# Scattering routed token rows with two indirect stores in flight, counted by two semaphores

### What is the reference?

```
x1  = x + L0(x, cond)                       # (x + x @ (base + A_b B_b^T)), added to x
shared = silu(x1 @ w1) * (x1 @ w3) @ w2
s   = sigmoid(concat(x1, t_emb) @ router_W);  topk_idx = top_k(s + bias, 2)
y_e = gelu(x1 @ W1e[e]) @ W2e[e]
out = x1 + (shared + sum over the two chosen experts of gate * y_e) / 3
```

### What does the change do?

The semaphores `scat` were one for each block (8); now there are two, one for each k. Scatter number n = 4b + t of each k waits until its semaphore shows the landing of all n scatters of the same k before it, so that GpSimd has at most two in flight, one of each k. Whoever waits for a block's rows now waits on both semaphores for the count up to that block.

```diff
-        scat = [sem(f"scat{b}") for b in range(NB)]
+        scat = [sem(f"scat{k}") for k in range(TOPK)]
...
+        def scattered(eng, b):
+
+            for k in range(TOPK):
+                eng.wait_ge(scat[k], 16 * TT * (b + 1))
+
         def tok_left(eng, b):
 
-            eng.wait_ge(scat[b], 16 * TT * TOPK)
+            scattered(eng, b)
             eng.wait_ge(x1_out[b], 16)
...
-            sp.wait_ge(scat[HELD], 16 * TT * TOPK)
+            scattered(sp, HELD)
...
                 for t in range(TT):
                     for k in range(TOPK):
                         c = (b * TT + t) * TOPK + k
+                        if b + t > 0:
+                            pool.wait_ge(scat[k], 16 * (b * TT + t))
                         pool.indirect_dma_start(
                             out=xs_d, out_offset=bass.IndirectOffsetOnAxis(ap=pos_int[:, c:c + 1].bitcast(U32), axis=0),
-                            in_=x1tok[b][:, t, :], in_offset=None).then_inc(scat[b], 16)
+                            in_=x1tok[b][:, t, :], in_offset=None).then_inc(scat[k], 16)
...
-            dve.wait_ge(scat[i], 16 * TT * TOPK)
+            scattered(dve, i)
```

### What does the profiler show before the change?

The page is one execution under the profiler, slowest core; times in us unless marked ns, Lnnn a source line. Parts: engine busy times, 40 slices in busy tenths (PEclk is TensorE's granted clock), DMA queues, the critical chain, the costliest instruction groups (busy, mean ns, idle before and its releaser), DMA issues.

```text
span 1060.7 us, 15148 instructions
## 1 busy us (share of the span) xinstructions
PE 1047.4 (99%) x5098; PEld 857.0 (81%) x5098; DVE 501.1 (47%) x1054; ACT 380.2 (36%) x655; POOL 154.8 (15%) x193
## 2 busy tenths in 40 slices
PE   8999999999999999999999999999999999999998
PEld 6677878887888888888888888788888888888887
DVE  3116546456235665566645663454434244342335
ACT  3213334331236665666566663312121121211211
POOL 2011487520000000000000000322200202002020
PEclk9999999999999999999999999999999999999999
DMA  9964697997416877887577654637303333033131
GB/s 319 376 220 152 229 317 275 311 292 224 109 42 183 268 221 220 250 264 215 158 196 221 207 166 119 199 120 233 114 11 79 119 79 119 0 79 119 40 119 40
DMA packets 150184, 186.20 MB, mean 176 GB/s; under 512 B 9838, under 2 KB 93806, under 8 KB 150150
## 3 DMA queue, kind: packets, MB, share of 16 engines
q1 hardware_dynamic: 138598, 151.13, 47.3%
q0 software_dynamic: 11552, 34.61, 9.7%
HBM read 118.09 MB, written 67.63 MB: 175 GB/s over the span
## 4 chain that ended last, share of the span: by engine, by line
PE 94%; DVE 2%; DMA 1%; issue 1%; POOL 0%; ACT 0%; SPq 0%; ACTq 0%; POOLq 0%; DVEq 0%
PE K L1552 11%; PE K L1554 11%; PE K L1553 11%; PE M L1552 5%; PE Rb L1554 5%; PE M L1554 5%; PE L L1554 5%; PE L L1552 5%; PE Rb L1552 5%; PE M L1553 5%; PE Rb L1553 5%; PE L L1553 5%; PE Rb L1657 3%; PE M L1587 2%; PE M L1589 2%; PE M L1588 2%
## 5 line engine op out<-in xcount | busy, mean ns | idle before, releaser
L493 ACT ACTIVATE slf<-K 128x512 f32<-128x512 f32 x64 | 38.2, 598 | 203.8 <-PE K L1554 203.8
L498 ACT CAST gTh<-slf 128x512 fp32r<-128x512 f32 x64 | 39.7, 621 | 182.5 <-DVE slf L508 180.9
L833 POOL DMA_INDIRECT yb<-ys_d,pos_fix x64 | 60.9, 952 | 273.0 <-DVE total L1471 202.0
L1552 PE MATMUL M<-w2h,gTh 128*128 128x512 f32 x256 | 99.8, 390 | 0.5 <-DVE gTl L512 0.5
L1554 PE MATMUL M<-w2h,gTl 128*128 128x512 f32 x256 | 99.6, 389 | 0.0
L1553 PE MATMUL M<-w2l,gTh 128*128 128x512 f32 x256 | 99.6, 389 | 0.0
L1552 PE MATMUL K<-x1h,w13h 128*128 128x512 f32 x224 | 87.2, 390 | 1.1 <-ACT yo L987 1.1
L1554 PE MATMUL K<-x1h,w13l 128*128 128x512 f32 x224 | 87.1, 389 | 0.0
L1553 PE MATMUL K<-x1l,w13h 128*128 128x512 f32 x224 | 87.1, 389 | 0.0
L508 DVE TENSOR_TENSOR slf<-L,slf 128x512 f32<-128x512 f32 x32 | 22.1, 691 | 132.0 <-PE L L1554 128.2
L1398 DVE TENSOR_TENSOR e2l<-e2raw,e2h 128x512 fp32r<-128x512 f32 x64 | 41.3, 687 | 79.8 <-ACT e2h L966 79.8
(11 more groups left out here) (286 smaller groups left out, 2469.0 us busy)
## 6 DMA issues: line engine op xcount, KB each, us to landing
w2c<-in_L_cond_w_dram SPq DMA_DIRECT2D x8, 2048.0 KB, 10.1
e1raw<-in_L_cond_W1e_dram SPq DMA_DIRECT2D x16, 1024.0 KB, 7.0
e2raw<-in_L_cond_W2e_dram SPq DMA_DIRECT2D x16, 1024.0 KB, 5.6
xr<-xs_d SPq DMA_DIRECT2D x64, 256.0 KB, 4.4
ys_d<-yo SPq DMA_DIRECT2D x32, 512.0 KB, 7.1
x_d<-x1tok SPq DMA_DIRECT2D x9, 1024.0 KB, 5.7
xs_d<-zeros SPq DMA_DIRECT2D x8, 1024.0 KB, 8.3
xres<-x_d SPq DMA_DIRECT2D x8, 1024.0 KB, 5.9
```

What stands on the lines that cost most here:

```text
L493: nc.scalar.activation(slf[:, h % 2], U[h % 2][:], ACT.Silu).then_inc(ffn.silu, 1)
L498: nc.scalar.copy(gTh[:, h % 2], slf[:, h % 2]).then_inc(ffn.g_hi, 1)
L833: pool.indirect_dma_start(out=yb[:, c, :], out_offset=None, in_=ys_d, in_offset=bass.IndirectOffsetOnAxis(ap=pos_fix[:, c:c + 1].bitcast(U ...
L1552: mm(o, ah, bh_, start=start, stop=False)
```

### How long did it take before?

| | before |
|---|---|
| time, median of 3 runs | 1062.85 us (1061.61 to 1062.99) |
| time of the profiled execution | 1062.91 us |
| its span | 1060.7 us |
| PE busy | 1047.4 us (99%) |
| POOL (GpSimd) busy | 154.8 us (15%) |
| L812, the 64 scatters, POOL busy | 66.6 us, 1041 ns each |
| first and last scatter start | 119.5 and 219.6 us |
| DMA packets | 186.20 MB, mean 176 GB/s |

### What happened to the run time?

The edit cost 2.0% of the run time.

The kernel with the change took 1084.04 us (median of 8 runs, 1082.58 to 1085.51) beside 1062.81 us of the kernel before (8 runs); the ratio is 1.0202 with a 95% interval of 1.0191 to 1.0213. It is 21 us slower. The profiled execution took 1081.88 us against 1062.91 us, so its trace shows 19.0 of the 21 us; its span is 1079.7 us against 1060.7.

What follows compares the result with a forecast made beforehand. It took TensorE as busy almost without a gap, with GpSimd's queue right beside it from 119 to 175 us. Block 7's factors 28 us later, less 2.5 us of slack, gave 25.5 us of stall: 1088 us, range 1071 to 1107.

Steps and rivals of the forecast that it cites:

- stall term: TensorE waiting for block 7's factors `SB`: of 32 x 0.88 = 28 us of delay, 25.5 us are stall, in two or three pieces.
- Where it acts: GpSimd's queue, 119 to 175 us: block 5's factors, behind sixteen scatters, come 14 us later and TensorE waits for all of it.
- The pace: GpSimd's scatters: a pair takes one 4.0 us landing plus 0.3 us, so one each 2.15 us, 0.88 us more than before.
- Its reason for the shorter landing: Scatters on the DMA queues: fewer in flight should land sooner, 4.0 us estimated against 4.7 in the middle before.
- The sum: Block 7's factors at TensorE: 32 x 0.88 = 28 us later, less 2.5 us of slack, so 25.5 us of stall.
- The late half: Scatters of blocks 4 to 7 lose another 28 us, finish near 275 us, and cost nothing; expert rows are needed later.

### Why was the prediction right, and which of its terms were off?

The main cause, as the runs show it: with two scatters in flight, GpSimd issues a row scatter every 1.95 us instead of 1.26 in the stretch that matters, and the low-rank factors `SB` of blocks 5, 6 and 7, which TensorE needs to close its tiles, stand behind 16, 24 and 32 of these scatters in its queue. TensorE waited 15.7 us for them where it had waited 1.2, and it worked at a lower clock after the stops, 4.0 us more for the same matmuls. Together that is 18.5 of the 19.0 us of the profiled execution (21 us between the medians, 1062.8 to 1084.0 us). With the limit on the scatters of blocks 4 to 7 alone the kernel took 1063.1 us, no slower than before, though GpSimd waited 52.6 us for landings there. With four in flight it took 1065.5 us. With the factors loaded from SyncE's queue, past the scatters, the waits for them were gone and the kernel took 1076.6 us; what remained came from other waits, told below.

The prediction was 1088 us in a range of 1071 to 1107. That the total came so near owes something to luck: a stall term that was 8.3 us too large stands beside a clock term of 1.5 us that was left out, and beside other waits that happened to be hidden. Its steps:

- **Where it acts: right.** It said that the loads of the factors are delayed in GpSimd's queue and that TensorE waits for them. The load of block 5's factors behind sixteen scatters already ended a wait of TensorE before (1.2 us), so the queue had no slack at its first load. The trace after shows the wait there grown to 9.62 us, less than the 14 us forecast: the load went out 10.5 us later, and from the start of its last part's issue to the matmul on it lay 2.85 us (151.71 to 154.56) instead of 5.52.
- **The pace: right in form, too large.** It said one landing plus 0.3 us for each pair, with a landing of 4.0 us, so 2.15 us each. Landing to next start measured 0.27 us; the landing fell from 4.7 us to 3.0 in the middle, more than was allowed for. But the middle isn't the pace: single landings of 7.2 us stop the pair in full, one of them for 5.22 us, so the pace was 1.95 us over the first sixteen. By the prediction's own form that is a landing of 3.6 us for a pair (2 x 1.95 - 0.27). The extra was 0.69 us each and not 0.88. The size varies: with the same limit the first sixteen took 2.03 us each with extra matmuls put into TensorE's waits and 2.15 us with the factors loaded from SyncE's queue.
- **Its reason for the shorter landing: not shown.** It held that fewer in flight land sooner. For blocks 0 to 3 they did, but the DMA engines were also less busy there (a share of 0.68 from 119 to 187 us against 0.93 from 119 to 167 before). With two in flight for blocks 4 to 7 alone, where the DMA engines stayed as busy as before (0.89 from 168 to 260 us against 0.90 from 168 to 220), the landing was 5.7 us in the middle against 5.6 without a limit. So fewer in flight was not enough to shorten it there.
- **The landing, by the Trainium skill.** The page "DMA: Bandwidth & Descriptors" (section "Anatomy of one DMA — SWDGE (gpsimd) path") gives about 2.0 us fixed, mostly the receipt of the last write, plus bytes over 436 GB/s. For 128 rows of 2 KB that is 2.6 us, an estimate by this page; the shortest landings of the trace were 2.7 us, so it agrees as the floor. The same page of the Trainium skill (section "Why a DMA increments its semaphore by 16 and not by 1") wants one semaphore for each transfer in flight, as a shared count can be met by parts of two transfers; the change keeps to that, and no run here shows what happens otherwise.
- **The sum: right in form.** It said 28 us of delay for block 7's factors less 2.5 us of slack, 25.5 us. Measured from the first scatter to the last load issued: 68.64 us against 47.26, 21.4 us of delay. The first scatter started 0.6 us earlier, and between the issue of that load and TensorE's use of it lay 4.35 us instead of 7.94, which takes up another 3.6 us. TensorE closed block 7's first tile at 191.93 instead of 174.71 us, 17.2 us later. The term of 25.5 us was 8.3 us too large: 6.6 us from the pace, and 1.7 from slack of 4.2 us counted as 2.5. Part of that is a slip: the prediction added the 5.38 us of a landing to the end of the load's issue (166.77 us), while they count from its start (166.25 us).
- **A term was missing.** TensorE's slower clock after a stop was not in the sum. From block 7's first closing matmul to the first matmul of the shared network it took 10.69 us against 9.15, 1.5 us more; the same loss after block 5's stop, some 3 us (6 us at half the clock), was swallowed, since the factors of blocks 6 and 7 came no sooner. With extra matmuls put into TensorE's waits ahead of blocks 5 and 7 the clock stayed at 1.00 from 140 to 160 us, the wait for block 6's factors grew from 1.3 to 5.1 us, and the time was 1083.6 us, which bears this out. 17.2 + 1.5 us is 18.7 of the 19.0.
- **The late half: right.** The scatters of blocks 4 to 7 were said to end near 275 us at no cost. The last one started at 270.01 us, and with the limit on them alone the time was 1063.1 us against 1063.0.
- **What the prediction didn't see.** It named only the factors. Behind them stands a row of other users of landed rows. With the factors loaded from SyncE's queue the kernel still took 1076.6 us, as VectorE waited 13.8 us for block 2's scatters before it could write over their buffer; with that wait gone as well it took 1079.2 us, by waits for the rows of blocks 3 and 5. In the change itself these cost nothing: with block 2's wait gone and the factors left in place it took 1083.6 us. Of the last 16 us the trace puts 12.3 on TensorE's stops of 7.4 and 4.9 us and 4.1 on the lower clock (busy 1051.5 us against 1047.4 for the same matmuls); no run took these two apart.

### What carries over to other kernels?

A limit on transfers in flight sets a pace of (landing + wake) / depth, so compare that with the pace of issue before choosing the depth: here a landing of some 4.7 us over four hid almost wholly under 1.26 us of issue, and over two it did not. Don't count on a shorter landing, as with busy DMA engines it stayed at 5.7 us with two in flight. Look at what else stands in the same in-order queue behind the limited transfers, a 16 KB load needed soon above all, and at every buffer that is reused once they have landed. Such waits don't add up: the latest one counts, and taking it away shows the next.

### What did the runs show of the hardware?

- With two scatters in flight those of blocks 0 to 3 landed in 3.0 us in the middle against 4.7 without a limit, at a busy share of the DMA engines of 0.68 against 0.93. Those of blocks 4 to 7, limited alone, took 5.7 us against 5.6, at 0.89 against 0.90. The longest hardly moved (7.3 against 7.2 us in blocks 0 to 3), and these long ones set much of the pace.
- TensorE's granted clock fell from 1.00 to 0.50, that is from 2.4 to 1.2 GHz, during a stop of 9.62 us and stayed there for some 6 us of full work afterwards; matmuls of 512 columns then started 0.43 us apart instead of 0.23. A stop of 1.32 us left it at 1.00. The Trainium skill, "TensorE: Matmul & The Clock Gate" (section "What's actually happening"), says that the gate has these two levels and follows how busy the engine has lately been; the trace agrees, with the fall during the stop of 9.62 us. The same page of the Trainium skill (section "Wait — 56ns, not 53.3ns?") gives 426.7 ns between such matmuls at the low level; the trace agrees with 0.43 us.
